# Parameter transfers issued from ScalarE's queue, X's from SyncE's at once, and six images' first statistics on ScalarE

## What was changed

The five parameter transfers move from the head of SyncE's stream to the head of ScalarE's, so that X's are the first that SyncE issues. Images 3, 6 and 21 join 13, 17 and 25 on ScalarE. It does 3, 6 and 13 before the first batch's roots, 17 behind them, and 21 and 25 before the second batch's roots. VectorE now waits for ScalarE's images in all three batches: for two of them, five, and six.

```diff
-BY_ACT = (13, 17, 25)
-ACT_UPTO = (0, 2, 3)
+BY_ACT = (3, 6, 13, 17, 21, 25)
+ACT_UPTO = (2, 5, 6)
...
         def _(sp):
-            sp.dma_start(adj_sb[:, :], adj_w).then_inc(params_loaded, 16)
-            sp.dma_start(aff_sb[:, :], aff_w).then_inc(params_loaded, 16)
-            for t, v in ((bcol, aff_b), (lbc, ln_b), (gcol, ln_g)):
-                sp.dma_start(t[:, :], v.rearrange("(c o) -> c o", o=1)).then_inc(params_loaded, 16)
             for i in range(LOADS):
...
         def _(act):
+
+            act.dma_start(adj_sb[:, :], adj_w).then_inc(params_loaded, 16)
+            act.dma_start(aff_sb[:, :], aff_w).then_inc(params_loaded, 16)
+            for t, v in ((bcol, aff_b), (lbc, ln_b), (gcol, ln_g)):
+                act.dma_start(t[:, :], v.rearrange("(c o) -> c o", o=1)).then_inc(params_loaded, 16)
             act.preload_act_table_set("natural_log_exp_and_others")
...
             for i in range(3):
                 if i == 0:
-                    statistics(0)
+                    for j in (0, 1, 2):
+                        statistics(j)
                 if i == 1:
-                    statistics(2)
+                    for j in (4, 5):
+                        statistics(j)
                 roots(i)
                 if i == 0:
-                    statistics(1)
+                    statistics(3)
...
             def batch_sums(i):
...
-                if i in (1, 2):
+                if i in (0, 1, 2):
 
                     dve.wait_ge(act_steps, 5 * ACT_UPTO[i])
```

## The computation

```python
x = x + L0_conv(_gn(x), accumulators)   # logsumexp product per position
x = x + L1_conv(_gn(x), adj_w, affine_w, affine_b, ln_g, ln_b)
# L0: log_w = log_softmax(log(acc), axis=2)
#     prod  = einsum('vhbk,vhks->vhbs', exp(xs - x_max), exp(log_w - w_max))
#     out   = log(prod) + x_max + w_max
# L1: A = softmax(5 * (nf adj_w nf^T - rowmax)),  nf = x / |x|
#     h = leaky(layernorm(A (x affine_w^T + affine_b)) * ln_g + ln_b)
```

## Baseline

| what | us |
|---|---|
| median of 3 runs (1127.36 to 1128.57) | 1127.9 |
| the profiled execution, its own time | 1127.59 |
| its span in the trace | 1125.9 |
| TensorE busy | 1046.5 (93%) |
| ScalarE busy | 923.6 (82%) |
| VectorE busy | 826.0 (73%) |
| GpSimd busy | 553.8 (49%) |

### One profiled run, no edit

The page is one execution under the profiler, slowest core; times in us unless marked ns, Lnnn a source line. Parts: engine busy times, 40 slices in busy tenths (PEclk is TensorE's granted clock), DMA queues, the critical chain, the costliest instruction groups (busy, mean ns, idle before and its releaser), DMA issues.

```text
span 1125.9 us, 21003 instructions
## 1 busy us (share of the span) xinstructions
PE 1046.5 (93%) x7392; PEld 791.2 (70%) x7392; DVE 826.0 (73%) x1571; ACT 923.6 (82%) x1827; POOL 553.8 (49%) x391
## 2 busy tenths in 40 slices
PE   1199999869999999999999999999999999999995
PEld 0055555547777777777777777777777777777773
DVE  7723555578777778777787778777777777777776
ACT  1699999447888888888888888888888888888885
POOL 0044555413555555555555555555555555555543
PEclk9999999979999999999999999999999999999998
DMA  8989999630222222224222222222222222222212
GB/s 357 394 335 398 418 407 417 276 132 19 76 76 76 76 76 76 84 86 169 96 76 77 76 83 85 78 82 89 76 77 84 76 76 76 76 85 76 76 57 95
DMA packets 46903, 158.15 MB, mean 140 GB/s; under 512 B 5848, under 2 KB 6732, under 8 KB 36556
## 3 DMA queue, kind: packets, MB, share of 16 engines
q1 hardware_dynamic: 46796, 156.78, 37.2%
HBM read 136.45 MB, written 20.31 MB: 139 GB/s over the span
## 4 chain that ended last, share of the span: by engine, by line
PE 85%; DMA 6%; DVE 5%; ACT 2%; issue 1%; POOL 1%; SPq 1%; POOLq 0%; DVEq 0%; ACTq 0%
PE PS L1181 22%; PE PS L1182 21%; PE PS L1183 21%; PE PS L1199 5%; PE PS L1158 5%; PE PS L1148 4%; DMA Wt<-acc 4%; PE PS L1193 3%; PE PS L1169 2%; DMA X<-x 2%; PE PS L1187 2%; DVE st L722 2%; DVE Pl L894 0%; SPq L277 0%; PE PS L1216 0%
## 5 line engine op out<-in xcount | busy, mean ns | idle before, releaser
L894 DVE TENSOR_TENSOR Pl<-PS,Ph 128x512 fp32r<-128x512 f32 x512 | 347.6, 689 | 108.1 <-ACT PS L567 99.9
L567 ACT ACTIVATE PS<-PS 128x512 f32<-128x512 f32 x512 | 302.6, 601 | 0.5 <-PE PS L1183 0.5
L566 ACT ACTIVATE Ph<-PS 128x512 fp32r<-128x512 f32 x384 | 229.2, 597 | 53.7 <-PE PS L1183 53.5
L1181 PE MATMUL PS<-Ph,hh 128*128 128x512 f32 x512 | 210.0, 410 | 1.1 <-DVE Pl L894 1.1
L1181 PE MATMUL PS<-uTh,nTh 128*128 128x512 f32 x512 | 200.3, 391 | 0.9 <-DVE uTl L873 0.9
L1182 PE MATMUL PS<-Pl,hh 128*128 128x512 f32 x512 | 200.7, 392 | 0.0
L1182 PE MATMUL PS<-uTl,nTh 128*128 128x512 f32 x512 | 199.9, 390 | 0.0
L417 POOL TENSOR_TENSOR X<-X 128x512 f32<-128x512 f32 x62 | 79.4, 1281 | 244.8 <-DVE X L916 244.8
L1183 PE MATMUL PS<-Ph,hl 128*128 128x512 f32 x512 | 199.8, 390 | 0.0
L1183 PE MATMUL PS<-uTh,nTl 128*128 128x512 f32 x512 | 199.7, 390 | 0.0
L383 POOL TENSOR_TENSOR LL<-LL 128x512 f32<-128x512 f32 x64 | 82.6, 1290 | 137.1 <-ACT LL L470 137.1
(11 more groups left out here) (133 smaller groups left out, 1714.1 us busy)
## 6 DMA issues: line engine op xcount, KB each, us to landing
Wt<-acc SPq DMA_DIRECT2D x64, 1024.0 KB, 7.2
X<-x SPq DMA_DIRECT2D x16, 1024.0 KB, 19.6
out<-X SPq DMA_DIRECT2D x64, 256.0 KB, 2.0
X<-factor_rows SPq DMA_DIRECT2D x63, 256.0 KB, 3.1
NU<-factor_rows SPq DMA_DIRECT2D x63, 256.0 KB, 3.5
SQ<-norm_rows SPq DMA_DIRECT2D x31, 512.0 KB, 3.6
out<-X SPq DMA_DIRECT2D x6, 512.0 KB, 4.7
X<-out SPq DMA_DIRECT2D x6, 512.0 KB, 6.2
```

Of the source, the lines that this page charges most:

```text
L566: act.activation(Ph[:, g % RING, :], sl, ACT.Exp, scale=SHARP)
L567: act.activation(sl, sl, ACT.Exp, scale=SHARP).then_inc(weights_ready, 1)
L894: dve.tensor_tensor(Pl[:, r, :], SL[r], Ph[:, r, :].bitcast(F32), ALU.subtract)\
L1181: pe.matmul(out_, lh, rh, start=start, stop=False)
```

## A guess before measuring

The chunk loop cannot begin before the third batch's statistics close (49.61 us). Three waits adding 7.4 us start VectorE at 16.0; with the 39.0 us chain that batch closes at 54.9, 5.3 later: 1133.0 us, 8 in 10 between 1126.0 and 1135.5.

## Measured

New time over old: 1.0074, so slower.

The changed kernel takes 1136.42 us (median of 6 runs, 1134.51 to 1137.76) against 1127.88 us: a ratio of 1.0074 with a 95% interval of 1.0061 to 1.0087, or 8.5 us more. Its profiled execution took 1136.67 us, with a span of 1134.9 us. The granted TensorE clock is 0.988 on average against 0.991; single runs of the two kernels lie between 0.987 and 0.991.

A forecast was written before the change was run, and what follows sets the result against it.

The forecast's parts named there:

- the sum behind the last parameter's landing: Start of the kernel: the third batch closes 39.0 us after VectorE's start, with break-even at a start of 10.6.
- setup: On VectorE before its statistics: these begin 3.84 us after the last parameter has landed.
- first batch: VectorE's statistics with two images taken off: the first batch's sums come 11.9 us after VectorE's start.
- roots: After the first batch's sums: the first roots come 5.1 us later, by the old distance.
- ScalarE's chain to image 21: Before the second batch closes: roots and image 17, 3.24 us; exponentials, 4.71; image 21, about 2.9.
- third batch: Last statistics before the chunk loop: the third batch closes 11.1 us after the second.
- the stage's shift carries through to the end: Chunk loop onward: what follows should move with the moment the third batch's statistics close.
- the size of the delay: Parameters competing with X: three waits behind X's 2.45 us transfers add 7.4 us, so VectorE starts at 16.0.
- The strongest way to the other side: Parameter landing: they still land near 4.8 us, and the time falls by 2.0 us to 1125.9.
- The gain of 2 us forecast for the six images: Statistics stage: with the old VectorE start of 8.61, the third batch closes at 47.6 us, 2.0 us earlier.
- X's head start: Start of X's transfers: 2.3 us of head start adds nothing, because ScalarE's chain ends last.

## Afterwards

### Why the prediction was wrong in its size

The prediction forecast 1133.0 us, slower by 5.1; it became 1136.42, slower by 8.5 and above the top of the range (1135.5).

**The main cause** is the parameters' late landing. On ScalarE's queue, beside X's stream on SyncE's, the last of five small transfers landed 16.44 us into the span instead of 4.77. VectorE's setup waits for all five, its statistics wait for the setup, and the chunk loop waits for all statistics. Four runs show it. With the parameters back at the head of SyncE's queue, and the six images kept on ScalarE, the time was 1127.15 us, no different from before. With the queue changed alone, and three images on ScalarE as before, it was 1139.46. With X held until the parameters had landed, they took at most 2.1 us each again and the kernel 1128.98 (a ratio of 1.001 to before, 0.9998 to 1.0022). With X in transfers of half the size, over all 128 partitions, the delay fell from 11.7 to 7.1 us and the time to 1132.47.

**What held.** Each term of the sum behind the last parameter's landing came out: setup 3.84 us, first batch 12.0 (forecast 11.9), roots 5.0 (5.1), ScalarE's chain to image 21 10.9 (10.85), third batch 11.1 (11.1); from VectorE's start on that is 39.0 in sum, as forecast. The same 39.0 came from starts at 15.75 and 24.29 in two other runs. That the stage's shift carries through to the end also held: 9.7 us at the third batch, 9.6 at the end of the chunk loop, and 8.5 in the time, whose interval (6.9 to 9.8 us) holds both.

**The step that failed** is the size of the delay. The prediction said that most of the five small transfers wait behind one of X's, and took three waits of 2.45 us, 7.4 in all. Measured were 11.67 us, which is 4.8 such waits: all five parameters paid, the first too (`adj_w`, 64 KB, landed 4.0 us after its issue instead of 1.8). With 11.67 in that place the prediction's own sum gives a start at 20.28 and the third batch at 59.3, where it was measured. The competition itself was foreseen, but charged to three transfers of five.

Why each of them pays shows in the packets, the pieces in which the DMA engines move a transfer. While both queues were at work they moved nearly equal numbers: 686 of the parameters' and 667 of X's between 2 and 16 us, 297 and 296 between 8 and 14. A parameter's transfer has 144 packets, at half a kilobyte as at 64 KB, and one of X's 1 MB has 144 too. At one for one each parameter then waits about as long as a transfer of X lasts; five times 2.45 us is an estimate of 12.2 us, against the 11.67 measured. With X in transfers of 0.5 MB, again of 144 packets and 1.28 us long at 410 GB/s, the same estimate gives 6.4 us, against 7.1. The whole transfer of X is not the unit itself: cutting each parameter into two transfers, 160 packets in all, moved the last landing from 16.44 to 20.45, where ten whole waits would have made it 28, and there the two queues moved 465 and 466 between 6 and 15 us.

One run does not fit. With X written to 64 partitions at a time, 240 packets of the parameters went beside 166 of X's between 6 and 11 us, and the last parameter landed at 18.20; why stays open.

The Trainium skill (DMA: Bandwidth & Descriptors, section Issuing engines are not separate DMA queues) says that transfers started by different engines run on the same 16 DMA engines and interleave, so that a second issuing engine saves only issue time. The runs agree: 2.3 us of issue were saved and 11.7 us of landing paid.

**The strongest way to the other side** was that the parameters still land near 4.8, for 1125.9 us. It did not happen with X in flight; with X held back the landing did come at 4.78, but then X starts at 4.77 instead of 0.82. The gain of 2 us forecast for the six images also needed X's head start, which the prediction had counted as worth nothing: with the parameters ahead of X on SyncE's queue, VectorE's first batch waited for X, the first roots came at 28.14 us (27.99 before), and the third batch closed at 50.15 us (49.61 before).

### What to carry to other kernels

A small transfer on which a whole stage waits belongs ahead of a long stream of large ones, not beside it on a second queue: here the head start of the stream was worth at most 2.3 us and the company cost 11.7. When several small transfers go beside such a stream, charge the wait to every one of them, the first too, by its packets and not by its bytes: here each had as many packets as 1 MB of the stream, and waited about as long as that took. Read the landing times one by one. A sum of chains (39.0 us from VectorE's start, in three runs with three starts) is worth making even where its first term is unknown, since it turns one measured landing into the time of the stage.

### What the runs showed of the hardware that was not expected

X written to 64 partitions at a time arrived at 227 GB/s instead of 427, though the transfers for the two halves stood in the queue one behind the other (32.2 us from issue to landing in the median). They did not overlap into the full rate: the DMA engines' busy share was 1.02 at either rate, and the kernel took 1160.45 us. The Trainium skill (SBUF — State Buffer, section Door 1: The DMA port swizzle) gives about 218 GB/s as the limit of partitions 0 to 63, since they reach 8 of the 16 ports; the 227 measured here lies a little above that.
